# Message sums of a graph network: the 700 row gathers are given 128 lanes where they had 125

## The diff under test

The tile of gathered rows, the tile of indices and the load of the indices take all 128 partitions (`LANES`). `gather_quads` itself is not edited: its slices over all partitions of `rows` and `now` now cover 128 instead of 125, so each gather fetches 128 rows. Rows 125 to 127 of `tile_src` are there already, for an earlier stage that uses them, and hold indices of nodes; nobody reads the rows that they bring. Readers of `rows` name the first 125 partitions. Apart from this, the load of the edge weights for the very last step takes quad number `QUADS - 1`, a constant, instead of an older register.

```diff
 def pass_quads(...):
     def stage(n, group):
-        sp.dma_start(now[:, n, :], g.tile_src[0:P, bass.ds(HALF * HALF * group, HALF * HALF)]).then_inc(staged[n], 16)
+        sp.dma_start(now[:, n, :], g.tile_src[:, bass.ds(HALF * HALF * group, HALF * HALF)]).then_inc(staged[n], 16)
...
 def message_sums(...):
-        rows = sc.sb("rows", [P, RING, HALF, D])
-        now = sc.sb("now", [P, STAGES, HALF * HALF], I32)
+        rows = sc.sb("rows", [LANES, RING, HALF, D])
+        now = sc.sb("now", [LANES, STAGES, HALF * HALF], I32)
...
-                wide(sp, rows[:, q, HALF - 1, :], g.more_rows[...], fetched[n])
+                wide(sp, rows[0:P, q, HALF - 1, :], g.more_rows[...], fetched[n])
...
-                            load_spread(k + 3, (q + 3) % AHEAD, quads[q])
+                            load_spread(k + 3, (q + 3) % AHEAD, QUADS - 1 if last and e == steps - AHEAD else quads[q])
...
-                dve.tensor_tensor(z[:, p, :, :], zp[:, p, :, :], rows[:, bass.ds(slot, 1), :, :]..., ALU.add).then_inc(added, 1)
+                dve.tensor_tensor(z[:, p, :, :], zp[:, p, :, :], rows[0:P, bass.ds(slot, 1), :, :]..., ALU.add).then_inc(added, 1)
```

More of the change, by code:

```diff
@@ L1157, in fetch @@
                 sp.wait_ge(stored[n % 2], before(len(OFTEN) // 2 * i + n // 2 + 1, 16 * len(PIECES)))
-                wide(sp, rows[:, q, HALF - 1, :], g.more_rows[bass.ds(len(OFTEN) * i + n, 1), :, :].rearrange("a p f -> (a p) f"), fetched[n])
+                wide(sp, rows[0:P, q, HALF - 1, :], g.more_rows[bass.ds(len(OFTEN) * i + n, 1), :, :].rearrange("a p f -> (a p) f"), fetched[n])
             pass_quads(sp, g, now, staged, rows_in, here, kept, added, HALF, OFTEN, 1, fetch, fetched, fetching)
@@ L1371, in add_rows @@
                 dve.wait_ge(active, after(k, 2))
-                dve.tensor_tensor(z[:, p, :, :], zp[:, p, :, :], rows[:, bass.ds(slot, 1), :, :].rearrange("p a j f -> p (a j) f"), ALU.add).then_inc(added, 1)
+                dve.tensor_tensor(z[:, p, :, :], zp[:, p, :, :], rows[0:P, bass.ds(slot, 1), :, :].rearrange("p a j f -> p (a j) f"), ALU.add).then_inc(added, 1)
             def batch(b, first=False, pointing=True, more=True, evicting=True, late=None):
```

## The program it belongs to

```python
src_f = x[src_idx]
dst_f = x[dst_idx]
ew = edge_weight[:, None]
msg_in = jnp.concatenate([src_f, dst_f, ew], axis=-1)
h = jax.nn.silu(msg_in @ mW1 + mb1)
messages = (h @ mW2 + mb2) * ew
aggregated = jax.ops.segment_sum(messages, dst_idx, num_segments=num_nodes)
```

## Where the time went without the edit

| what | us |
|---|---|
| median of 3 runs | 5900.02 |
| the profiled execution's own time | 5903.05 |
| its span in the trace | 5900.9 |
| first gather of this stage starts | 4785.9 |
| last gather of this stage starts | 5831.4 |
| first and last `add_rows` (VectorE) start | 4852.1, 5835.2 |
| stretch 4900 to 5700: GpSimd, TensorE, VectorE busy | 636.4, 704.2, 501.2 |

### Its profile

How to read it: one execution, slowest core, us unless ns; L and a number is a source line. 1 busy time by engine, 2 the same in 40 slices (tenths; PEclk the granted TensorE clock), 3 DMA queues, 4 the chain that set the end, 5 groups by cost and what they waited for, 6 DMA issues and landing times. The chain is left out here.

```text
span 5900.9 us, 121545 instructions
## 1 busy us (share of the span) xinstructions
PE 3694.7 (63%) x28023; PEld 3174.9 (54%) x28024; DVE 4068.7 (69%) x8991; ACT 1474.0 (25%) x3625; POOL 3136.7 (53%) x3112
## 2 busy tenths in 40 slices
PE   6887885455555544555555445555554549888875
PEld 5774443455555543555555435555554449777764
DVE  8998424777777767777777677777776677666643
ACT  4775101011111120111111201111111115444443
POOL 0000000667766726676667267676773047777774
PEclk9998997577777876777787757777777769999986
DMA  6873551334444423344444234334442225444442
GB/s 159 221 214 101 140 144 41 85 100 102 103 102 101 104 59 91 99 103 101 102 103 105 63 84 101 100 101 104 105 106 63 55 58 135 119 115 113 117 110 66
DMA packets 561694, 618.38 MB, mean 105 GB/s; under 512 B 153808, under 2 KB 499132, under 8 KB 561570
## 3 DMA queue, kind: packets, MB, share of 16 engines
q0 software_dynamic: 144000, 231.83, 17.3%
q10 hardware_dynamic: 254649, 235.22, 13.5%
q1 hardware_dynamic: 162921, 149.85, 9.7%
HBM read 520.51 MB, written 91.69 MB: 104 GB/s over the span
## 5 line engine op out<-in xcount | busy, mean ns | idle before, releaser
L615 POOL DMA_INDIRECT rows<-row_table,now x2340 | 2269.9, 970 | 1794.7 <-issue 1504.2
L903 PE MATMUL sums<-both,hot 125*125 125x137 f32 x5376 | 1015.1, 344 | 908.2 <-DVE acc L1003 725.9
L903 PEld LDWEIGHTS sums<-both,hot 125*125 125x125 f32 x5376 | 868.0, 234 | 991.5 <-DVE acc L1003 554.6
L600 POOL DMA_INDIRECT rows<-node_table,now x700 | 833.2, 1190 | 508.4 <-issue 502.0
L893 PE MATMUL zp<-parts,hot_t 125*125 x8100 | 788.0, 262 | 205.9 <-DVE z L982 110.3
L893 PEld LDWEIGHTS zp<-parts,hot_t 125*125 125x125 bf16 x8100 | 754.3, 172 | 240.4 <-issue 238.7
L835 ACT CAST hot<-hot 125x500 f32<-125x500 bf16 x672 | 408.7, 608 | 1815.9 <-PE sums L903 1645.6
L982 DVE TENSOR_TENSOR z<-zp,rows 125x528 f32<-125x528 f32 x672 | 475.6, 708 | 491.1 <-issue 166.3
L995 DVE TENSOR_TENSOR both<-rows,turn 125x512 f32 (+1 forms) x672 | 457.2, 681 | 89.1 <-issue 46.0
L1278 PE MATMUL mixture<-row_parts,at 125*125 125x384 bf16 x2500 | 467.8, 341 | 77.2 <-DVE at L1335 77.2
L988 DVE TENSOR_REDUCE both<-z 125x16 f32<-125x512 f32 x672 | 457.1, 680 | 4.4
(11 more groups left out here) (467 smaller groups left out, 4469.0 us busy)
## 6 DMA issues: line engine op xcount, KB each, us to landing
hot_t<-hots_t ACTq DMA_DIRECT2D x902, 122.1 KB
hot<-hots ACTq DMA_DIRECT2D x896, 122.1 KB
counts<-pairs SPq DMA_DIRECT2D x55, 685.1 KB
rows<-row_table,now POOLq DMA_INDIRECT x2340
spread_slots<-slot_table POOLq DMA_DIRECT2D x56, 488.3 KB, 5.4
hots_t<-hot_t SPq DMA_DIRECT2D x112, 218.8 KB
hots<-hot_dst SPq DMA_DIRECT2D x112, 218.8 KB
pairs<-cells SPq DMA_DIRECT2D x25, 685.1 KB
```

The source lines that it names most:

```text
L600: pool.indirect_dma_start(rows[:, q, j, :], None, table, bass.IndirectOffsetOnAxis(ap=now[:, n, lane + j:lane + j + 1], axis=0)).then_inc( ...
L615: pool.indirect_dma_start(rows[0:lanes, q, j, :], None, table, bass.IndirectOffsetOnAxis(ap=now[0:lanes, n, lane + j:lane + j + 1], axis=0 ...
L903: ins = pe.matmul(sums[:, p, 0:ACCW], hot32[:, p, j * P:(j + 1) * P], values[:, p, j, :], start=j == 0, stop=j == HALF - 1)
```

## Expected

GpSimd's 700 gathers were taken to bound the message sums: 5900 us less 172 us gives 5728, plus 10 us for steps without picks and jitter gives 5738 us, range 5724 to 5765.

## On the chip

New time over old: 0.9718, so faster.

The kernel after takes 5733.93 us (median, 5733.52 to 5738.11), the one before 5900.49 us beside it: a ratio of 0.9718, 95% interval 0.9707 to 0.973. The medians differ by 166.6 us; the runs of before lie between 5895.77 and 5903.73 us. The profiled execution of after took 5733.8 us, its span is 5731.7 us.

The account below looks back on a forecast made before the run.

Parts of the forecast that it names:

- What bounds the stage: Message sums: GpSimd, issuing 700 gathers one behind the other and hardly ever waiting, sets the pace, 1.495 us each.
- The size of the gain: Message sums: the 700 gathers lose 0.245 us each, 172 us, all on the path, which alone gives 5728 us.
- TensorE as the next limit: Message sums: TensorE takes 3.77 us a step against GpSimd's new 3.91; 192 steps with picks end at about 5576 us.
- the 10 us: Added for the last 32 steps, without picks, missing 2.7 us a step by 0.3 to 0.8, and for jitter.
- The lanes, not the table: Attention stage, same table: a 128-lane gather takes 0.94 us, 125-lane ones 1.19 us, so lanes make the difference.
- The feared opposite: Message-sum gathers keep 1.19 us and grow by 128/125, 0.03 us each, ending at about 5920 us; chance of slower 0.01.

## Review

### Why the prediction was right

**What bounds the stage.** The prediction said that GpSimd, which issues 700 gathers one behind the other, sets the end of the message sums, so that time taken off each gather comes off the program. That held. From first to last start the gathers fell from 1045.5 to 876.1 us, by 169.4 us, and the profiled span by 169.2 us. With the gathers put back to 125 lanes, and all else of the change kept, the kernel took 5903.85 us, ratio 1.0001 to the kernel before. The main cause is this: the gather instruction of 128 lanes keeps GpSimd busy for 0.944 us, that of 125 for 1.188 us, and 700 of them stand one behind the other on the path that ends the program.

**The size of the gain.** The prediction took 0.245 us for each gather from neighbouring gathers of the attention stage, 172 us in all. The page of the profile shows 833.2 us of gathers before and 664.0 after: 169.2 us, 0.242 us each. The term was 3 us too large, for two reasons: it came from times with two decimals (the medians differ by 0.244 us, 170.8 us in all), and a few gathers are longer than the median (up to 1.415 us after), so that the mean fell by less, from 1190 to 949 ns. The gap of 0.30 us behind each stayed. The medians of all runs differ by 166.6 us, and the runs of the kernel before scatter by 8 us, so only the sum of the gathers in the traces shows these 3 us.

**TensorE as the next limit.** The prediction gave TensorE 3.77 us a step, the end of the picks at about 5576 us, and added 10 us to the end of the program for steps without picks that might miss their pace and for jitter. Here it was off. TensorE did a step in 3.57 us. The 3.77 us came from one stretch of the kernel before, 4900 to 5100 us, which was taken as a stretch in which the steps always had gathered rows before them. Cut into quarters it shows that this holds for three of the four. These are the first and the last quarter, once for all engines and once for the 12 matmuls of `spread_rows` alone (stretch, us, then busy us and instructions of TensorE first):

```profile
4900.00:4950.00 50.00, 50.00 (x452) 45.80 (x451) 38.94 (x49) 29.43 (x75) 39.92 (x34) 1.00 0.51 136
5050.00:5100.00 50.00, 43.92 (x373) 39.04 (x371) 28.35 (x37) 23.32 (x58) 39.63 (x34) 1.00 0.45 117
```

```profile
4900.00:4950.00 50.00, 12.00 (x168) 11.55 (x168) 1.00 0.51 136
5050.00:5100.00 50.00, 10.01 (x132) 9.32 (x132) 1.00 0.45 117
```

In each of the first three quarters TensorE was busy all 50 us and did 168/12 = 14 steps, 3.57 us each, as in the kernel after. In the last it did 11, and VectorE waited 14.8 us for gathered rows. So the trace of before already held TensorE's own pace, and it is faster than the 3.91 us a step at which the gathers come.

In the kernel after, the last pick matmul began at 5542.1 us, and 121 us were left for the last 32 steps. The granted clock fell there, to 0.85 between 5500 and 5600 us, as the prediction had feared, but TensorE had idle time to spare (busy 81.58 of 100 us). The last step began 2.9 us behind the last gather's start, closer than the 3.8 us before. So the 10 us, whose 0.3 to 0.8 us a step stood on no row, did not come. What came instead was 2.0 us more between the last gather and the end. They come from a gap of TensorE at the start of the next stage, 4.12 us in place of 0.76, which also stood in the kernel with most pick matmuls left out (4.07 us) and not in the ones with 125 or 126 lanes throughout (0.76 us in both); its cause stays open. The overstated gain and the overstated tail partly cancel: 5738 us was forecast and 5733.93 measured, so that part of this closeness is luck.

That TensorE does not set the end was tested. With 4 matmuls to a pick in place of 25, which leaves out most of the picked rows, TensorE had 57 to 58 us of gaps in each 200 us between 5100 and 5500, and the kernel took 5730.21 us, ratio 0.9718, as in the kernel after. The time went over into VectorE's waiting for gathered rows, 198.5 us over the stage in place of 84.6.

**The lanes, not the table.** The prediction argued so from 128- and 125-lane gathers side by side on one line. It held: on this stage's table the same two times came out, 0.944 and 1.188 us. The feared opposite, that three more rows would make the instruction longer by their share, 128/125, missed the point that the number of rows matters less than how it divides. In two runs that gave 20 different lane counts to the gathers of one kernel, the instruction's time follows the count cut into the most equal parts up to 16: 128 is 16 parts of 8 rows and takes 0.95 us, 125 is 5 parts of 25 and takes 1.19, 127 cannot be divided and takes 2.55. The line 0.842 us plus 0.01345 us for each row of a part was drawn after the first ten counts and then met all of the other ten within 0.04 us. By it 125 to 128 saves (25 - 8) x 0.01345 = 0.229 us; measured were 0.244. The number of packets does not give the price by itself: against 128 lanes, 126 have 16 packets more for each gather and take 0.031 us longer, 125 have 48 more and take 0.244 us longer.

The Trainium skill (DMA: Bandwidth & Descriptors, "Why a DMA increments its semaphore by 16 and not by 1") says that a DMA, other than some direct copies issued by GpSimd, is spread over the largest number of engines up to 16 that divides the slowest dimension of both sides, so that 127 partitions fall to one. The divisors of the 20 counts agree with it, on indirect gathers issued by GpSimd; the traces here show the times of the instruction, not which DMA engines took part. And by the Trainium skill (Perfetto Trace Analysis, "DMA Instruction — SWDGE (GPSIMD)") the end of such an instruction in the profile is the end of the writing of descriptors, not of the moving. That fits a longer instruction at fewer rows (125 against 128) and more packets (48 for each gather); that the cost is paid in writing the largest part's descriptors was argued here and not shown.

### What to carry to other kernels

Where an engine that issues gathers one by one sets the pace, look at how the lane count divides before looking at how many rows there are: a few rows that nobody reads can make each gather shorter, here by 0.244 us of 1.188 us, and one row too few or too many can cost 1.6 us (127 against 128). A neighbouring stage that runs the same instruction in both shapes gives the price before anything is built. And an engine that is busy 200.00 of 200 us need not set the end of its stage: it may be working through a lead that another engine gave it. Compare the paces of the two, and look at what the last steps of the stage wait for. The pace of a busy engine is read from a stretch in which it never paused, so cut a stretch that is not busy throughout into smaller ones first: here 3.77 us a step became 3.57.

### What the hardware showed that I had not expected

A gather of 127 rows keeps GpSimd for 2.55 us and one of 126 for 0.98 us. Below that, fewer rows buy next to nothing as long as the count is a multiple of 16: 128, 112, 96 and 64 lanes take 0.95, 0.93, 0.91 and 0.90 us. TensorE's granted clock stayed at 1.00, that is 2.4 GHz, through 600 us of unbroken work; with most pick matmuls left out, and gaps of 57 to 58 us in each 200, its mean was 0.88, and the kernel was no slower for it.
